# Two sums over partitions moved from TensorE to GpSimd, and one reordering on ScalarE, in a post-norm transformer block

### Which function is being tuned?

```python
def attn(x, W, b):
    qkv = jnp.einsum('bsd,fd->bsf', x, W) + b
    q, k, v = jnp.split(qkv, 3, axis=-1)
    attn = jnp.einsum('bik,bjk->bij', q, k) / k.shape[-1]
    attn = jax.nn.softmax(attn, axis=1)
    return jnp.einsum('bij,bjk->bik', attn, v)

def _ternary(w):
    scale = jnp.maximum(jnp.mean(jnp.abs(w)), 1e-08)
    w_t = jnp.clip(jnp.round(w / scale), -1.0, 1.0)
    return w + jax.lax.stop_gradient(w_t - w)

def ffn(x, W1, b1, W2, b2):
    h = jnp.einsum('bsd,fd->bsf', x, _ternary(W1)) + b1
    h = jax.nn.gelu(h, approximate=False)
    return jnp.einsum('bsf,df->bsd', h, _ternary(W2)) + b2

x = _layernorm(x + attn(x, W, b))
x = _layernorm(x + ffn(x, W1, b1, W2, b2))
```

### What does the change do?

The constant term and the total of the first weight (W1) are summed over the partitions by GpSimd's `partition_all_reduce` in place of products with ones; the total of the second weight stays with TensorE. VectorE makes the constant's bias from it ahead of the first values, and GpSimd has both reductions ahead of its low parts of the values. A few waits go or move with them. On ScalarE the two copies that make the high part of the transposed x1 (first half) stand ahead of the normalisation of tile 4, the fifth, and no longer behind it.

```diff
--- before.py
+++ after.py
@@ -64,9 +64,11 @@
         PARTS = 4
         PART = D * FF // P // PARTS
         abs_part, part_sum = sb("abs_part", [P, 2, PARTS]), sb("part_sum", [P, 2, 2])
-        dot_sum = sb("dot_sum", [P, 2])
+        dot_sum = sb("dot_sum", [P, 1])
+
+        total, dot_total = sb("total", [P, 2]), sb("dot_total", [P, 1])
         scale, cut = sb("scale", [P, 2]), sb("cut", [P, 2])
-        CONSTS = 8
+        CONSTS = 7
 
 
         xt_hi, xt_lo = sb("xt_hi", [P, DC, S], F32R), sb("xt_lo", [P, DC, S], F32R)
@@ -125,7 +127,6 @@
         ps_m = psum[:, 0:DC, 0:D + 2]
         ps_bias = psum[:, 2, 0:2 * DC].rearrange("p (c z) -> p c z", z=2)
         ps_g = [psum[:, bank, :] for bank in (4, 5, 7, 6)]
-        ps_dot = psum[:, 2, 2 * DC:2 * DC + 2]
         ps_v = [psum[:, bank, 0:DV] for bank in (6, 7, 3, 2, 6, 7, 6, 7)]
         ps_sums = psum[:, 6, 0:2]
         ACC = [7, 4, 6, 5, 1, 7, 4, 6, 7, 4, 6, 7, 4, 6, 7, 5]
@@ -148,10 +149,10 @@
         x_loaded = [sem(f"x_loaded{h}") for h in range(NH)]
         out_stored = sem("out_stored")
         const_set, bqk_set, dot_set = sem("const_set"), sem("bqk_set"), sem("dot_set")
-        m_psum, bias_psum, dot_psum = sem("m_psum"), sem("bias_psum"), sem("dot_psum")
+        m_psum, bias_psum, dot_summed = sem("m_psum"), sem("bias_psum"), sem("dot_summed")
         m_hi_act, m_hi_dve, m_lo_set = sem("m_hi_act"), sem("m_hi_dve"), sem("m_lo_set")
         wv_hi_set, wv_lo_set, wb_hi_set, wb_lo_set, bias_set = sem("wv_hi_set"), sem("wv_lo_set"), sem("wb_hi_set"), sem("wb_lo_set"), sem("bias_set")
-        sign_set, abs_set, abs_summed, abs_psum = sem("sign_set"), sem("abs_set"), sem("abs_summed"), sem("abs_psum")
+        sign_set, abs_set, abs_summed, total_set, abs_psum = sem("sign_set"), sem("abs_set"), sem("abs_summed"), sem("total_set"), sem("abs_psum")
         scale_set, cut_set, tern_set = sem("scale_set"), sem("cut_set"), sem("tern_set")
         xt_hi_set, xt_lo_set = sem("xt_hi_set"), sem("xt_lo_set")
         g_psum, g_hi_set, g_lo_set = sem("g_psum"), sem("g_hi_set"), sem("g_lo_set")
@@ -247,9 +248,6 @@
                                                        for f in range(DC)])
                 last.then_inc(bias_psum, 1)
 
-                pe.wait_ge(bqk_set, 2)
-                products(ps_dot, [(ones[:], dot_sum[:])]).then_inc(dot_psum, 1)
-
             def values(j):
 
                 rows_j = slice(j * P, (j + 1) * P)
@@ -259,10 +257,6 @@
                     pe.wait_ge(wb_hi_set, 1)
                 elif j == 3:
                     pe.wait_ge(bias_set, 1)
-                    pe.wait_ge(dot_set, 1)
-                elif j == TPH:
-
-                    pe.wait_ge(scale_set, W1 + 1)
                 elif j > TPH:
 
                     pe.wait_ge(g_lo_set, min(DC + j - TPH, NH * DC))
@@ -340,12 +334,11 @@
                 for half in range(NH):
                     score_half(j, half)
 
-            def totals(n):
-
-                pe.wait_ge(abs_summed, n + 1)
-
-                pe.wait_ge(v_taken, [1, 7][n])
-                products(ps_sums, [(ones[:], part_sum[:, n, :])]).then_inc(abs_psum, 1)
+            def total_w2():
+
+                pe.wait_ge(abs_summed, W2 + 1)
+                pe.wait_ge(v_taken, TILES - 1)
+                products(ps_sums, [(ones[:], part_sum[:, W2, :])]).then_inc(abs_psum, 1)
 
             def mix_part(i, js):
 
@@ -457,13 +450,13 @@
             for j in range(TPH):
                 values(j)
             scores(0)
-            score_half(1, 0); totals(W1); score_half(1, 1)
+            scores(1)
             values(4); g_unit(2); scores(2)
             g_unit(3); values(5); scores(3)
             scores(4)
             values(6); scores(5)
             values(7); scores(6)
-            totals(W2); scores(7)
+            total_w2(); scores(7)
             first_mixes()
             for i in range(FIRST, 6):
                 mix(i)
@@ -608,8 +601,8 @@
             load_gelu()
             for k in range(3):
                 normalise(k)
+            t_high(0)
             normalise(4)
-            t_high(0)
             normalise(5)
             gelus([0])
             normalise(6)
@@ -642,14 +635,12 @@
                 nc.vector.memset(eps_tuple[:, :, 2:3], D * LN_EPS).then_inc(const_set, 1)
                 nc.vector.memset(zero[:], 0.0).then_inc(const_set, 1)
                 nc.vector.memset(part_sum[:], 0.0).then_inc(const_set, 1)
-                nc.vector.memset(dot_sum[:], 0.0).then_inc(const_set, 1)
                 nc.vector.memset(v_bias[:, D + 1:DV], 0.0).then_inc(const_set, 1)
                 for f in range(DC):
                     dve.wait_ge(wqk_loaded[f], 16)
                 nc.vector.tensor_tensor(bqk[:], bq_bk[:, :, 0], bq_bk[:, :, 1], ALU.mult).then_inc(bqk_set, 1)
-                dve.wait_ge(const_set, CONSTS)
                 dve.wait_ge(bqk_set, 1)
-                nc.vector.tensor_reduce(dot_sum[:, 0:1], bqk[:], AX_X, ALU.add).then_inc(bqk_set, 1)
+                nc.vector.tensor_reduce(dot_sum[:], bqk[:], AX_X, ALU.add).then_inc(bqk_set, 1)
                 dve.wait_ge(m_psum, 1)
                 nc.vector.tensor_scalar(wv_hi[:, :, D:DV], ps_m[:, :, D:D + 2], SCALE, None, ALU.mult).then_inc(wb_hi_set, 1)
                 dve.wait_ge(wb_hi_set, 1)
@@ -662,19 +653,18 @@
                                                    ALU.mult, ALU.subtract).then_inc(m_lo_set, 1)
                 xt_low(0)
                 xt_low(1)
-
                 dve.wait_ge(bias_psum, 1)
-                dve.wait_ge(dot_psum, 1)
                 nc.vector.tensor_scalar(g_bias[:], ps_bias[:, :, 1], SCALE, None, ALU.mult).then_inc(bias_set, 1)
-                nc.vector.tensor_scalar(v_bias[:, D:D + 1], ps_dot[:, 0:1], SCALE, None, ALU.mult).then_inc(dot_set, 1)
                 dve.wait_ge(wv_hi_set, 1)
                 nc.vector.tensor_tensor(wv_lo[:, :, 0:D], wv_raw[:], wv_hi[:, :, 0:D].bitcast(F32),
                                         ALU.subtract).then_inc(wv_lo_set, 1)
 
             def take_values(j):
                 if j == 0:
+                    dve.wait_ge(dot_summed, 1)
+                    dve.wait_ge(const_set, CONSTS)
+                    nc.vector.tensor_scalar(v_bias[:, D:D + 1], dot_total[:], SCALE, None, ALU.mult).then_inc(dot_set, 1)
                     dve.wait_ge(bv_loaded, 16)
-                    dve.wait_ge(const_set, CONSTS)
                     dve.wait_ge(dot_set, 1)
                 dve.wait_ge(v_psum, j + 1)
                 nc.vector.tensor_tensor(v_f[:, j, :], ps_v[j], v_bias[:], ALU.add).then_inc(v_taken, 1)
@@ -692,8 +682,11 @@
 
             def thresholds(n):
 
-                dve.wait_ge(abs_psum, n + 1)
-                nc.vector.tensor_scalar(scale[:, n:n + 1], ps_sums[:, 0:1], 1.0 / (D * FF), MIN_SCALE,
+                if n == W1:
+                    dve.wait_ge(total_set, 1)
+                else:
+                    dve.wait_ge(abs_psum, 1)
+                nc.vector.tensor_scalar(scale[:, n:n + 1], [total[:, 0:1], ps_sums[:, 0:1]][n], 1.0 / (D * FF), MIN_SCALE,
                                         ALU.mult, ALU.max).then_inc(scale_set, 1)
                 dve.wait_ge(scale_set, n + 1)
                 nc.vector.tensor_scalar(cut[:, n:n + 1], scale[:, n:n + 1], 0.5, None, ALU.mult).then_inc(cut_set, 1)
@@ -917,6 +910,11 @@
                 for i in range(half * TPH, (half + 1) * TPH):
                     nc.gpsimd.tensor_tensor(x1[:, i, :], x1[:, i, :], b2_row, ALU.add).then_inc(b2_added, 1)
 
+            pool.wait_ge(bqk_set, 2)
+            nc.gpsimd.partition_all_reduce(dot_total[:], dot_sum[:], P, bass.bass_isa.ReduceOp.add).then_inc(dot_summed, 1)
+            pool.wait_ge(abs_summed, 1)
+            nc.gpsimd.partition_all_reduce(total[:, 0:1], part_sum[:, W1, 0:1], P,
+                                           bass.bass_isa.ReduceOp.add).then_inc(total_set, 1)
             pool.wait_ge(const_set, CONSTS)
             for j in range(TILES):
                 v_low(j)
```

### What did one profiled run look like?

One profiled execution on the slowest core, in us unless ns is written; L12 is line 12 of the kernel. 1 busy time (PEld: TensorE's weight loads), 2 busy tenths in 40 slices (PEclk: granted clock), 3 DMA queues, 4 the chain that ended last, 5 costly groups with the idle time before them and its releaser, 6 DMA issues.

```text
span 102.0 us, 1618 instructions; the slowest of 8 cores (101.0 to 102.0 us)
## 1 busy us (share of the span) xinstructions
PE 96.4 (95%) x551; PEld 84.4 (83%) x551; DVE 77.9 (76%) x168; ACT 60.8 (60%) x103; POOL 32.9 (32%) x66
## 2 busy tenths in 40 slices
PE   5999999999999999999999999999999999999930
PEld 5889998788888888888888888688898988999920
DVE  1019595799999999998939976979979769685770
ACT  5027759799994999779300605347998366842030
POOL 0000000021322543247602826962391350404250
PEclk9999999999999999999999999999999999999999
DMA  2899999600000000000000000000000002000122
GB/s 54 204 315 325 315 289 403 186 1 0 0 3 0 0 0 3 6 0 0 0 0 0 0 6 0 3 0 0 0 0 0 0 6 96 7 3 32 71 103 103
DMA packets 2456, 6.46 MB, mean 63 GB/s; under 512 B 272, under 2 KB 784, under 8 KB 2192
## 3 DMA queue, kind: packets, MB, share of 16 engines
q1 hardware_dynamic: 2448, 6.36, 19.8%
HBM read 5.31 MB, written 1.05 MB: 62 GB/s over the span
## 4 chain that ended last, share of the span: by engine, by line
PE 81%; DVE 6%; POOL 5%; issue 2%; ACT 1%; POOLq 1%; DVEq 0%; ACTq 0%
PE psum L221 63%; PE psum L380 7%; PE psum L241 4%; POOL rstd L905 3%; PE psum L379 3%; DVE x L746 2%; DVE stats L754 2%; DVE x1t_lo L788 1%; DVE x L736 1%; PE psum L293 1%; POOL shift L909 1%; PE psum L298 1%; POOL neg_mean L903 1%; PE psum L376 1%; PE psum L402 1%
## 5 line engine op out<-in xcount | busy, mean ns | idle before, releaser
L380 PE MATMUL psum<-v_hl,p_hi 128*128 128x512 f32 x56 | 20.0, 395 | 0.0
L539 ACT ACTIVATE x<-x,shift,rstd 128x256 f32<-128x256 f32 x11 | 6.6, 599 | 22.1 <-POOL shift L909 22.1
L379 PE MATMUL psum<-v_hl,p_lo 128*128 128x256 f32 x56 | 15.7, 280 | 0.0
L891 POOL TENSOR_TENSOR v_scaled<-v_f,p_rsum 128x256 f32<-128x256 f32 x8 | 5.8, 719 | 26.1 <-DVE p_rsum L723 25.9
L556 ACT ACTIVATE p_f<-psum,column 128x512 f32<-128x512 f32 x16 | 10.8, 688 | 3.9 <-PE psum L221 3.9
L221 PE MATMUL psum<-xt_hi,g_lo 128*128 128x512 f32 x32 | 12.7, 396 | 0.0
L221 PE MATMUL psum<-xt_hi,g_hi 128*128 128x512 f32 x32 | 12.5, 391 | 0.0
L221 PE MATMUL psum<-xt_lo,g_hi 128*128 128x512 f32 x32 | 12.5, 391 | 0.0
L727 DVE TENSOR_TENSOR p_lo<-p_f,p_hi 128x1024 fp32r<-128x1024 f32 x8 | 11.9, 1487 | 0.5 <-ACT p_hi L529 0.5
L380 PEld LDWEIGHTS psum<-v_hl,p_hi 128*128 128x128 f32 x56 | 10.5, 188 | 2.1
L905 POOL TENSOR_TENSOR rstd<-mean_var,neg_half 128x1 f32<-128x1 f32 x16 | 10.0, 626 | 3.9 <-DVE mean_var L758 3.8
(11 more groups left out here) (106 smaller groups left out, 225.0 us busy)
## 6 DMA issues: line engine op xcount, KB each, us to landing
tern_raw<-in_w_t SPq DMA_DIRECT2D x2, 1024.0 KB, 11.3
x<-in_x SPq DMA_DIRECT2D x2, 512.0 KB, 13.7
out<-x SPq DMA_DIRECT2D x3, 256.0 KB, 2.4
wqk<-in_w_qk SPq DMA_DIRECT2D x2, 257.0 KB, 3.6
p_f<-in_x_t SPq DMA_DIRECT2D x2, 256.0 KB, 4.9
p_f<-in_x_t SPq DMA_DIRECT2D x1, 512.0 KB, 6.7
wv_raw<-in_w_v SPq DMA_DIRECT2D x1, 256.0 KB, 5.4
out<-x SPq DMA_DIRECT2D x2, 128.0 KB, 2.0
```

The lines of the kernel that those rows point to most:

```text
L379: nc.tensor.matmul(*low, start=False, stop=False)
L380: last = nc.tensor.matmul(*high, start=False, stop=j == TILES - 1)
L539: nc.scalar.activation(x1[:, i, :], x1[:, i, :], ACT.Identity, bias=shift[:, k:k + 1], scale=rstd[:, k:k + 1]).then_inc(normed_act, 1)
```

### How long did it take before?

| | |
|---|---|
| time, median of 3 runs | 103.73 us (103.64 to 103.81) |
| time of the profiled execution | 103.78 us |
| its span on the slowest core | 102.0 us (all cores 101.0 to 102.0) |
| granted TensorE clock, mean by core | 0.992 to 1.000 |
| TensorE busy | 96.4 us, 95% of the span |
| VectorE busy | 77.9 us, 76% |
| ScalarE busy | 60.8 us, 60% |
| GpSimd busy | 32.9 us, 32% |
| chain that ended last | PE 81%, DVE 6%, POOL 5% |

### Did it help?

Change in run time: -1.0%.

The kernel after the change took 102.72 us (median of 26 runs), against 103.82 us for the kernel before in the same 26 rounds. The ratio is 0.9895, with a 95% interval of 0.9874 to 0.9916: 1.1 us faster, between 0.9 and 1.3 us. The forecast was 103.1 us, some 0.65 us faster.

What follows compares the result with a forecast made beforehand. TensorE was taken to bound the kernel where the change acts. Savings of 0.4 + 0.15 + 0.2 = 0.75 us, less perhaps 0.1 for GpSimd's reduction, gave about 0.65 us less: 103.1 us, range 102.8 to 104.5.

Steps and rivals of the forecast that it cites:

- W1's total: At the score products: removing TensorE's pair of tiny products for the first weight's total saves about 0.4 us.
- the ScalarE order: Before the first up product: transposed high part no longer behind a 0.60 us normalisation, ending a 0.19 us wait; 0.2 us.
- the constant's 0.15 us: Ahead of the first product with M: the constant's pair costs 0.36 us, but M's split was only just ready; about 0.15.
- TensorE bounds the kernel: Where the change acts, TensorE's products follow almost without a gap up to the last mixes; VectorE runs close behind.
- GpSimd's reduction: W1's total ahead of VectorE's second row maximum: a reduction of 1.5 to 2 us, estimated, costs perhaps 0.1 us.
- The way to a slower kernel: Reduction over 3 us or code loading holds VectorE; last low parts and residuals late, 104.7 us; slower overall 0.29.

### Why the kernel became faster by more than the 0.65 us that were forecast

The kernel went from 103.82 to 102.72 us (ratio 0.9895, 0.9874 to 0.9916). By the starts of TensorE's products, the gain has three parts of like size: 0.51 us from W1's total, 0.46 us from the ScalarE order and 0.37 us from tiles that came to lie elsewhere in memory.

The direction and the two main mechanisms of the forecast held. Its sum failed at two terms above all: the places of the tiles, for which it put nothing and which gave 0.37 us, and the ScalarE order, put at 0.2 us where 0.46 was lost. W1's total was a little too small, and the constant's 0.15 us did not exist; that this covered part of what the other terms lacked is luck. The three parts make 1.34 us, just above what the time shows (1.1 us, 0.9 to 1.3). Some of W1's part can be lost again where W1 lands late, as said below; whether that is the whole difference is not shown.

- **TensorE bounds the kernel, so what leaves its list comes back as time.** Right. The stretches up to the mixes and to the first transpose, 22.35 and 17.79 us, kept their lengths within 0.01 us, and no new wait of TensorE appeared.
- **W1's total: forecast 0.4 us.** Right in mechanism, a little small: the stretch from the first score product to the fifth values product went from 6.00 to 5.49 us. The forecast took the weight loader's idle time of 0.44 us and did not compare the starts of products. But the gain is not safe, and the time alone does not show it. With this part alone the kernel was not measurably faster (ratio 0.9999, 0.9959 to 1.0038), although the stretch was as short, and the median span of its cores fell by 0.25 us only. On five of eight cores TensorE lost 0.16 to 0.55 us more on its way to the mixes. On three of the five it stood before the low part of g (the input times M, a factor of the scores), behind ScalarE's work on W1, which began later than before (14.92 against 14.37 us, medians); on the other two the reason is open.
- **The ScalarE order: forecast 0.2 us.** Right in mechanism, priced at less than half. The reordering puts the two copies that make the transposed high part ahead of a 0.60 us normalisation, and the first up product's wait was read as the 0.19 us in its bracket. In the starts of products the interruption cost 0.46 us: from the last mix product ahead of it to the next one behind the up products it took 1.62 us, and with the reordering alone 1.16. Alone it measured 0.9938 (0.9914 to 0.9962), against 0.998 that 0.2 us would give.
- **The constant: forecast 0.15 us.** Wrong: nothing. With it alone the ratio was 1.0018 (0.9985 to 1.0051). On core 0 the first product with M (the product of the two weight matrices in the scores) starts 1.04 us after the bias products with or without the constant's pair of products between them, since it waits for VectorE's high part of M; on other cores it waits still longer, for the transposed input. The forecast saw that the part of M was just ready and still took a gain; the pair fitted into the wait altogether.
- **GpSimd's reduction: forecast 1.5 to 2 us, costing 0.1.** No row stood behind this estimate, and it was four to five times too long. W1's reduction took 0.38 to 0.39 us, and VectorE waited 0.20 us for the total, in time that it had. The Trainium skill, page "GPSIMD Engine Reference", section 3.2, gives 247,699 ns for a `tensor_reduce` along the partitions at [128, 2048], another instruction than this one; that would be an estimate of 0.12 us for a column, without what each instruction costs by itself. Here one column took 0.39 us, and 0.36 each in a row of six (2.17 us); no run here reduces more columns, so how that time splits is not shown.
- **The way to a slower kernel: a reduction of over 3 us, or code that must be loaded, that holds VectorE until the last low parts and the residuals come late.** Such a danger is real, but by another path. With six more reductions ahead of the total, VectorE stood still for 2.35 us and the kernel took 103.69 us, a microsecond more than after the change; TensorE lost it at the copy of the fifth values and at a low part of g, and not at the last low parts. A long pause of GpSimd did come: ahead of the constant's reduction, which had time until 14.62 us, and again behind W1's. Its first scaled values started 6.7 to 7.6 us after W1's reduction, 4.3 to 5.2 us after their inputs were ready, against 0.15 us before. It cost nothing here: TensorE's stretches up to the mixes and behind them did not lengthen, and GpSimd's last low part ended at 49.72 us on core 0, against 50.20 before.
- **The missing cause: 0.37 us from the places of tiles.** The new tiles push all tiles behind them by 64 bytes in each partition, the split hidden values among them, which are the weights of the down products. These follow one another every 0.117 us instead of 0.120, and there are 129 of them. The shift alone, with no other change, made the kernel faster (0.9961, 0.9935 to 0.9987) and gave exactly that spacing; the changed kernel with the old places had 0.120 us again. The other stretches changed by at most 0.04 us with the places. W2, the other operand of these products, did not move. Why 64 bytes matter to the down products, and whether it is the hidden values or another moved tile that is read or written meanwhile, stays open.

### What carries over to other kernels?

Price a wait on a pipelined TensorE by the distance between the starts of the products around it against their usual spacing, and not by the idle time in its bracket: 0.19 us there was 0.46 us in the kernel. A small product that stands in a wait for something else costs nothing, so look for what the product behind it waits for before counting it. Before moving a sum to GpSimd, look at what GpSimd does next: here its next work of another kind began about 7 us after the reduction, which was hidden only because there was room. After any change to the allocation, compare the spacing of products whose code did not change: here a third of the gain came from tiles that moved, and a test with padding alone tells such an effect from the change itself.

### What did the hardware show that was not expected?

- A shift by 64 bytes of the tiles that TensorE reads changed the spacing of 128x128 by 128x256 float32r products from 0.120 to 0.117 us, on each of the eight cores and in both directions of the test (14.94 or 14.95 against 15.11 or 15.12 us for the first down stretch). The mixes, read from tiles that moved as well, kept theirs.
- GpSimd began its first reduction late, and again its first elementwise product behind the reductions. On core 0 the constant's sum was ready at 4.50 us (4.35 + 0.15) and the reduction began at 9.54, its idle time put down to "issue"; the second reduction began 0.10 us after its sum. Over the eight cores and the four kernels that have it, the constant's reduction began between 7.52 and 10.94 us. In the kernel with W1's reduction alone, that one, at 18.50 on core 0, began 0.14 us after its sum though it was the first. That fits a preparation that begins with the kernel and ends some 7.5 to 11 us into it. The constant was needed at 14.62 us, so its late reduction cost nothing.
- Behind the reductions, in the four kernels that have W1's, the first elementwise product began 6.65 to 7.66 us after the last reduction on every core, with its inputs ready 4.3 to 5.3 us earlier. With the constant's reduction alone, which ended over 11 us ahead of that product, six of eight cores show no delay; the other two were 1.3 and 1.4 us late, which stays open. The Trainium skill, page "GPSIMD Engine Reference", section 2.1, says that the first call to freshly loaded code pays a load of about 6 us which no instruction of the profile shows. The idle times of 6.65 to 7.66 us, and of 7.1 to 10.5 us ahead of the first reduction, agree with that, and after the change the profile puts both down to "issue"; no run here shows the load itself.
